# Starting 17 routed tiles of a mixture-of-experts layer before the last batch is routed

### What is the reference?

```python
def ffn(x):                                   # x is a normalized copy
    h = layernorm(x) * g1 + b1
    q, k, v = (h @ W for W in (Wq, Wk, Wv))   # 16 heads of 8
    x = x + softmax(q @ k.T / sqrt(8)) @ v @ Wo
    m = layernorm(x) * g2 + b2
    probs = softmax(m @ Wg)                   # 8 experts
    wts, idx = top_k(probs, 2)
    wts = wts / sum(wts)
    y = [gelu(m @ W1[e] + b1[e]) @ W2[e] + b2[e] for e in range(8)]
    return x + sum(wts[k] * y[idx[k]] for k in range(2))

x = x + 0.5 * ffn(layernorm(x))
x = x + retention(layernorm(x))
x = x + 0.5 * ffn(layernorm(x))
```

### Which lines change?

Whatever the inputs are, 3 batches route 6144 rows, and at least 17 tiles of 256 rows of single experts are full by then. A first list, made in the last attention group from the counts of three batches, holds 17 full tiles; `mix` starts on it after attention. The last batch's routing steps are placed between the iterations of `mix` (`LATE_AT`, `late_work`); its residual, norm statistics and normalized rows move from GpSimd to VectorE. A second list holds the other 22 tiles, and their row loads wait for the last scatters. In PSUM, the late steps use banks 0 and 1, a tile's turned rows share the bank of its up product, and the order of an iteration on TensorE is up, turn of the next tile, down. The ring of outgoing tiles grows from 4 to 8.

The core of the diff:

```diff
+EARLY = -(-(2 * (TOK - SEQ) - EXPERTS * (SLOTS - 1)) // SLOTS)
+REST = MOE_TILES - EARLY
...
-NY = 4
+NY = 8
...
+    if g == GROUPS - 1:
+        jobs[1] = ("cnt",)
+        jobs[14] = ("cx", CHUNKS - 2)
...
-TAIL = (("cx", CHUNKS - 2), ("cx", CHUNKS - 1), ("wo", CHUNKS - 2), ("wo", CHUNKS - 1), ("zt", CHUNKS - 2),
-        ("zt", CHUNKS - 1), ("lg", CHUNKS - 2), ("lg", CHUNKS - 1), ("pre", BATCH - 1), ("cnt",))
+LAST = CHUNKS - 1
+LATE = (("wo", LAST - 1), ("cx", LAST), ("wo", LAST), ("zt", LAST - 1), ("lg", LAST - 1), ("zt", LAST),
+        ("lg", LAST), ("pre", BATCH - 1), ("cnt",))
+LATE_AT = {0: LATE[2:3], 1: LATE[3:4], 2: LATE[4:5], 3: LATE[5:6], 4: LATE[6:7], 7: LATE[7:9]}
...
+                    if i == EARLY:
+                        sp.wait_ge(list_ready, 2 * layer + 2)
                     e = sp.value_load(listed[0:1, 0, i:i + 1], min_val=0, max_val=EXPERTS - 1)
                     sp.dma_start(wt[n % NWT][:, :], w[bass.ds(e, 1), :, :].rearrange("o p n -> (o p) n")
                                  ).then_inc(wt_loaded[n % NWT], 16)
                     if i == 0:
-                        for half in range(2):
-                            sp.wait_ge(scattered[half], 16 * 2 * KT * (layer * BATCH // 2 + BATCH // 2))
+                        sp.wait_ge(scattered[0], 16 * 2 * KT * (2 * layer + 2))
+                        sp.wait_ge(scattered[1], 16 * 2 * KT * (2 * layer + 1))
+                    if i == EARLY:
+                        sp.wait_ge(scattered[1], 16 * 2 * KT * (2 * layer + 2))
                     sp.dma_start(xt[n % NWT][:, :, :], rows_dram[bass.ds(row_of(i), SLOTS), :].rearrange(
                         "(p h) d -> p h d", h=2)).then_inc(xt_loaded[n % NWT], 16)
...
+            def root(layer, c):
+
+                n = layer * CHUNKS + c
+                pool.wait_ge(ln_ready, n + 1)
+                pool.wait_ge(zn2_ready, n)
+                chain.link(pool.tensor_scalar(var2[:, :], mv2[:, :, 1], EPS, None, ALU.add))
+                pool.tensor_tensor(rs2[:, :], var2[:, :], inverse_root[:, :], ALU.pow).then_inc(root_ready, 1)
+
             def send(layer):
 
+                b = BATCH - 1
+                root(layer, LAST - 1)
+                root(layer, LAST)
+                pool.tensor_scalar(zn2[:, b % 2, :, :, AT_PLACE],
+                                   tab[:, C_DEST:C_DEST + 2 * KT].rearrange("p (k t) -> p k t", k=2),
+                                   float(2 * layer * TOK + b), None, ALU.add).then_inc(row_ready, 2)
                 for i in range(MOE_TILES):
+                    if i == 5:
+                        add_before(layer, b)
+                    if i == 6:
+                        pool.wait_ge(copied, 2 * (layer + 1))
+                        scatter(layer, b, range(KT))
...
+                late_aside(layer, ("cx", LAST))
                 for i in range(MOE_TILES):
+                    if i == 6:
+                        expo(layer, BATCH - 1)
                     n = layer * MOE_TILES + i
...
+                    for job in LATE_AT.get(i, ()):
+                        if job[0] != "wo":
+                            late_aside(layer, job)
+                    if i in (1, 3):
+                        copy_rows(layer, LAST - 1 if i == 1 else LAST)
...
+            def residual(layer, c):
+
+                i = late(layer, ("wo", c))
+                if c == LAST - 1:
+                    chain.need()
+                dve.wait_ge(late_filled, i + 1)
+                wide = wide_x[c]
+                ins = dve.tensor_tensor(wide, wide, ps[:, i % 2, :], ALU.add)
+                ins.then_inc(late_taken[i % 2], 1)
+                dve.wait_ge(late_taken[i % 2], i // 2 + 1)
+                for j in range(4):
+                    last = dve.bn_stats(st2[:, j, :], wide[:, j * D:(j + 1) * D])
+                chain.link(last)
+                for j in range(4):
+                    last = dve.bn_aggr(mv2[:, j, :], st2[:, j, :])
+                last.then_inc(ln_ready, 1)
+                xs = x[:, c * 512:(c + 1) * 512]
+                dve.scalar_tensor_tensor(out=xs, in0=wide, scalar=0.5, in1=xs, op0=ALU.mult,
+                                         op1=ALU.add).then_inc(x_halved, 1)
+
+            def rows_out(layer, c):
+
+                b = BATCH - 1
+                dve.wait_ge(root_ready, 2 * layer + c - LAST + 2)
+                dve.wait_ge(ln_ready, layer * CHUNKS + c + 1)
+                if c == LAST - 1:
+                    dve.wait_ge(scattered[b % 2], 16 * 2 * KT * (2 * layer + 1))
+                for j in range(4):
+                    last = dve.tensor_scalar(zn2[:, b % 2, 0, c % 2 * 4 + j, 0:D], wide_x[c][:, j * D:(j + 1) * D],
+                                             mv2[:, j, 0:1], rs2[:, j:j + 1], ALU.subtract, ALU.mult)
+                last.then_inc(zn2_ready, 1)
+
+            def late_work(layer, i):
+
+                b = BATCH - 1
+                if i == 0:
+                    residual(layer, LAST - 1)
+                if i == 1:
+                    rows_out(layer, LAST - 1)
+                    residual(layer, LAST)
+                if i == 2:
+                    rows_out(layer, LAST)
+                steps = {4: (0, 2), 5: (2, 9), 6: (9, 17), 7: (17, 21), 8: (21, 27)}
+                for k in range(*steps.get(i, (0, 0))):
+                    gate_step(layer, b, k)
+                if i == 8:
+                    list_counts(layer)
+                if i == 9:
+                    list_rest(layer)
...
+            def list_early(layer):
+
+                dve.wait_ge(s_taken, S_SLOT[layer, "cnt"] + 1)
+                tiles_of(C_FULL, ALU.is_ge)
+                running(n_of)
+                expert, row = expert_rows(EARLY, n_of)
+                dve.tensor_copy(listed[:, 0, 0:EARLY], expert)
+                dve.tensor_copy(listed[:, 1, 0:EARLY], row).then_inc(list_ready, 1)
+                chain.link(dve.tensor_tensor(low, ends, n_of, ALU.subtract))
+                dve.tensor_scalar(low, low, float(EARLY), None, ALU.min)
+                chain.link(dve.tensor_scalar(ends, ends, float(EARLY), None, ALU.min))
+                chain.link(dve.tensor_tensor(used, ends, low, ALU.subtract))
+
+            def list_counts(layer):
+
+                j = late(layer, ("cnt",))
+                dve.wait_ge(late_taken[j % 2], j // 2 + 1)
+                tiles_of(C_STEPS, ALU.is_gt)
+                dve.tensor_tensor(ahead[:, 0:e - 1], n_of[:, 0:e - 1], used[:, 1:e], ALU.subtract)
+                chain.link(dve.tensor_tensor(to_do, n_of, used, ALU.subtract))
+                running(to_do)
+
+            def list_rest(layer):
+
+                expert, row = expert_rows(REST, ahead)
+                chain.link(dve.scalar_tensor_tensor(out=row, in0=used[:, 0:1].broadcast_to([1, REST]),
+                                                    scalar=float(SLOTS), in1=row, op0=ALU.mult, op1=ALU.add))
+                dve.tensor_copy(listed[:, 0, EARLY:MOE_TILES], expert)
+                dve.tensor_copy(listed[:, 1, EARLY:MOE_TILES], row).then_inc(list_ready, 1)
...
                 for i in range(MOE_TILES + 1):
                     if i + 1 < MOE_TILES:
                         take_turned(i + 1)
                     if i >= 1:
                         take_down(i - 1)
+                    late_work(layer, i)
...
+                pe.wait_ge(s_taken, S_LAST[layer])
+                late_aside(layer, ("wo", LAST - 1))
                 turn_context(layer, GROUPS - 1, 1)
-                for job in TAIL:
-                    aside(layer, job)
+                late_aside(layer, ("cx", LAST))
+
...
-                        pe.wait_ge(mx_ready, n - 1)
+                        pe.wait_ge(gelu_done, FB * (n - 1))
                     for h in range(2):
-                        last = pe.transpose(ps[:, 6 + n % 2, h * P:(h + 1) * P], xt[n % NWT][:, h, 0:D], ident)
+                        last = pe.transpose(ps[:, 2 + 2 * (n % 2), h * P:(h + 1) * P], xt[n % NWT][:, h, 0:D], ident)
...
-                pe.wait_ge(s_taken, S_LAST[layer])
                 pe.wait_ge(max_taken, M_LAST[layer])
                 turn_in(0)
                 for i in range(MOE_TILES + 1):
+                    if i < MOE_TILES:
+                        up(i)
                     if i + 1 < MOE_TILES:
                         turn_in(i + 1)
-                    if i < MOE_TILES:
-                        up(i)
                     if i >= 1:
                         down(i - 1)
+                    for job in LATE_AT.get(i, ()):
+                        late_aside(layer, job)
```

More of the change, by code:

```diff
@@ L70 @@
 C_STEPS = C_BASE + EXPERTS
-C_UPTO = C_STEPS + REGION // SLOTS
+C_FULL = C_STEPS + REGION // SLOTS
+C_UPTO = C_FULL + REGION // SLOTS
 C_TILE = C_UPTO + EXPERTS * EXPERTS
@@ L136, in score_slots @@
                     order += [(layer, "s", g, s, 2), (layer, "s", g, s, 3)]
-        order += [(layer,) + job for job in TAIL]
     return {key: i for i, key in enumerate(order)}
@@ L158 @@
```

(148 more changed lines are left out.)

17 lines of the change are left out of this document (10 added, 7 removed).

### Where does the old version spend its time?

The page is one execution under the profiler, slowest core; times in us unless marked ns, Lnnn a source line. Parts: engine busy times, 40 slices in busy tenths (PEclk is TensorE's granted clock), DMA queues, the critical chain, the costliest instruction groups (busy, mean ns, idle before and its releaser), DMA issues.

```text
span 2092.2 us, 41607 instructions
## 1 busy us (share of the span) xinstructions
PE 1758.4 (84%) x15688; PEld 770.3 (37%) x15688; DVE 1499.4 (72%) x2301; ACT 1384.7 (66%) x2719; POOL 686.3 (33%) x1062
## 2 busy tenths in 40 slices
PE   2799999999999971998474899999999999944994
PEld 1122232233223231998361222233232232324884
DVE  4889989988999902343456899889989999512434
ACT  1389988888888860443231689888988888832441
POOL 1130152354043065445020210440542332264443
PEclk8599999999999995999695799999999999966997
DMA  3222322211110001665201110110111100004676
GB/s 112 72 97 82 131 91 82 89 39 36 30 38 18 3 22 58 213 218 174 81 0 61 33 41 24 33 32 19 52 33 32 36 28 11 13 11 148 219 218 199
DMA packets 82964, 153.04 MB, mean 73 GB/s; under 512 B 19472, under 2 KB 46608, under 8 KB 82768
## 3 DMA queue, kind: packets, MB, share of 16 engines
q1 hardware_dynamic: 73680, 131.66, 19.6%
q0 software_dynamic: 9088, 18.76, 2.5%
HBM read 93.92 MB, written 56.44 MB: 72 GB/s over the span
## 4 chain that ended last, share of the span: by engine, by line
PE 52%; DVE 22%; ACT 10%; DMA 5%; issue 4%; POOL 4%; SPq 2%; POOLq 0%; DVEq 0%; ACTq 0%
DVE nmax L906 17%; PE ps L1357 16%; PE ps L1328 10%; ACT pbuf L762 8%; PE ps L1342 7%; PE ps L1424 4%; PE ps L1436 4%; DMA xt<-rows_scratch 3%; PE ps L1232 3%; PE ps L1261 1%; POOL rows_scratch L592 1%; ACT ct L740 1%; PE ps L1293 1%; DMA qkv<-y_scratch 1%; PE ps L1279 1%
## 5 line engine op out<-in xcount | busy, mean ns | idle before, releaser
L906 DVE TENSOR_REDUCE nmax<-ps 128x2 f32<-128x1024 f32 x1024 | 1191.7, 1215 | 134.4 <-PE ps L1342 133.0
L762 ACT ACTIVATE pbuf<-ps 128x512 f32<-128x512 f32 x2048 | 1106.8, 597 | 177.9 <-PE ps L1328 159.6
L1357 PE MATMUL ps<-pbuf,vst 128*32 128x256 f32 x8192 | 656.7, 393 | 18.2 <-ACT ct L740 18.2
L1342 PE MATMUL ps<-ks,qs 48*128 48x512 bf16 x2048 | 413.1, 398 | 75.2 <-DVE nmax L906 38.7
L1328 PE MATMUL ps<-qs,ks 51*128 51x512 bf16 x2048 | 413.6, 391 | 0.5
L1357 PEld LDWEIGHTS ps<-pbuf,vst 128*32 128x32 f32 x8192 | 163.7, 108 | 381.5 <-issue 238.6
L1328 PEld LDWEIGHTS ps<-qs,ks 51*128 51x128 bf16 x2048 | 104.5, 93 | 413.6 <-ACT pbuf L762 338.8
L516 POOL CAST nm<-negm 128x16 bf16<-128x16 f32 x64 | 13.1, 204 | 740.0 <-DVE negm L914 738.9
L784 ACT ACTIVATE mh<-ps,wt 128x256 f32<-128x256 f32 x312 | 126.1, 470 | 167.6 <-PE ps L1424 167.4
L602 POOL DMA_INDIRECT y_scratch<-ysb,goes x156 | 149.3, 957 | 181.3 <-DVE ysb L1126 157.0
L1342 PEld LDWEIGHTS ps<-ks,qs 48*128 48x128 bf16 x2048 | 101.2, 95 | 173.2 <-DVE nmax L906 106.4
(11 more groups left out here) (170 smaller groups left out, 1288.3 us busy)
## 6 DMA issues: line engine op xcount, KB each, us to landing
wt<-in_w SPq DMA_DIRECT2D x78, 578.0 KB
rows_scratch<-wt SPq DMA_DIRECT2D x52, 417.5 KB, 4.5
part_scratch<-qkv SPq DMA_DIRECT2D x32, 384.0 KB, 2.6
ks<-part_scratch SPq DMA_DIRECT2D x384, 32.0 KB
qs<-part_scratch SPq DMA_DIRECT2D x384, 32.0 KB
xt<-rows_scratch SPq DMA_DIRECT2D x78, 130.0 KB
qkv<-y_scratch SPq DMA_DIRECT2D x16, 512.0 KB, 7.2
y_scratch<-ysb,goes POOLq DMA_INDIRECT x156
```

The source lines that it names most:

```text
L762: act.activation(pbuf[:, step % 3, u, :], ps[:, s_bank(i), :], ACT.Exp, scale=SCALE).then_inc(s_taken, 1)
L906: dve.tensor_reduce(nmax[:, half, kh, 4 * j + 2 * u:4 * j + 2 * u + 2], ps[:, bank:bank + 2, :], AX.X, ALU.max, negate=True).then_inc(max_ ...
L1342: last = mm(ps[:, bank + hb, :], qs[G % 3][rows, pair, first:first + P], ks[G % 3][rows, pair, kh * 512:kh * 512 + 512], start=True, stop= ...
L1357: last = mm(ps[32 * u:32 * u + 32, PV_BANK, cut], vst[G % 2][:, s % 8, u, :], pbuf[:, (G * 16 + s) % 3, u, cut], start=(s % 8 == 0 and par ...
```

### How long did it take before?

| | |
|---|---|
| median of 3 runs | 2090.37 us |
| profiled execution | 2094.03 us, span 2092.2 us |
| TensorE busy (matmul) | 1758.4 us, 84% |
| VectorE busy | 1499.4 us, 72% |
| ScalarE busy | 1384.7 us, 66% |
| GpSimd busy | 686.3 us, 33% |
| DMA | 153.04 MB, 73 GB/s mean |

### What did the forecast say?

Nothing works in parallel between attention and the routed tiles; after that TensorE sets the pace. Gain 138 + 3 - 2 x (4 + 5 + 8) = about 107 us, so 1984 us expected, between 1962 and 2012.

### Faster or slower?

New time over old: 0.9476, so faster.

The changed kernel takes 1979.99 us (median of 4 runs, 1979.01 to 1984.06) where the kernel before took 2091.99 us in the runs beside it: a ratio of 0.9476, 95% interval 0.9464 to 0.9487 (the medians by themselves divide to 0.9465), 112 us less. The profiled execution has a span of 1977.9 us.

A forecast was written before the change was run, and what follows sets the result against it.

The forecast's parts named there:

- What leaves the path: Between attention and the first routed product: all but about 4 us of turning goes, so 65 us a layer leave.
- Slow start at half clock: First routed products after attention: they lose their slow start, 3.62 us at half the granted clock, under 2 at full.
- TensorE's late products inside the loop: Last batch's projection, turns, logits and counts take TensorE's time inside the loop of routed tiles: about 5 us a layer.
- TensorE waiting for VectorE in the second to fourth tile: VectorE takes residual and normalization, some 20 us over ten tiles; TensorE waits for it in order, about 8 us.
- What the loop gives back: Loop of routed tiles: late products about 5 us a layer and waits for VectorE about 8 come back.
- A tile of 3.85 us: Routed tiles: TensorE sets the pace, 26 matmuls and about 3.85 us a tile; 17 tiles are about 65 us.
- Table changes hide in ScalarE's slack: Late routing inside the loop: the exponential's two table changes hide mostly in ScalarE's slack.
- The scatters end some 67 us after the start: GpSimd under the tiles: scatters take 20 us and end some 67 us after the start, close before tile 17 needs them.
- The doubled ring absorbs the sends: Outgoing tiles: the doubled ysb ring absorbs the sends that queue behind the scatters on GpSimd.
- The way to a slower kernel: Tile's turn shares its predecessor's up-product bank; if overlap breaks, 5.6 us a tile, 137 us more, about 2120; slower 0.03.

### Why was the prediction right?

The forecast was 1984 us, between 1962 and 2012; the kernel before took 2091.99 us and the changed one 1979.99. The main cause of the outcome is that the routed tiles no longer wait for the last batch's routing: the gap on TensorE between attention and the first routed product fell from 69.3 to 3.7 us in the first layer and from 68.6 to 2.9 us in the second (the latter counted from the turn of the last context). That the overlap does most of it was shown by taking it away: with all of the change but with the routing and its scatters finished ahead of the first tile, the kernel took 2053.01 us against 2089.38 before; with only the scatters under the tiles 2006.64; with all of it 1979.99.

The mechanism that was forecast is the one that the runs show. Two of its steps missed: where TensorE waits inside the loop, and what the loop had cost before. Each step in turn, with figures from the two traces:

- *What leaves the path, 65 us a layer.* Measured 65.6 and 65.7. Right. The prediction gave all of it to the early start. With the routing finished ahead of the tiles, 36 us of gain were left over, from the chain that is shorter with VectorE making the normalized rows (12.0 us after attention instead of 26.3) and from the changed loop. The forecast took the whole gap off at once, so this changes its explanation and not its number. No run hides the old, longer chain under the tiles, so what the rebuilt steps add once there is overlap stays open.
- *Slow start at half clock, about 1.5 us a layer.* Right: the first up product took 1.99 us at a granted clock of 1.00 (2.4 GHz), right behind attention. Before, it took 3.62 us at 0.50 (1.2 GHz), behind a gap in which TensorE was busy for 11.5 of 69 us. The Trainium skill (TensorE: Matmul & The Clock Gate, "What's actually happening") says that the default state is throttled and activity releases it. These two products agree with that.
- *TensorE's late products inside the loop, about 5 us a layer.* Measured from start to start in the first layer: 1.00 for the projection, 0.46 and 0.44 for the turns, 0.82 and 0.81 for the logits, 0.66 for places and counts, 4.2 us in all. Nearly right.
- *TensorE waiting for VectorE in the second to fourth tile, about 8 us a layer.* This term was mis-sized and misplaced. In the first layer the waits for the residual and the normalized rows were 1.23 and 2.53 us, 3.8 us together: VectorE's own work for the two is 7.4 us and not the 20 that the prediction named (0.68, 0.87, 0.38, 0.66 and 1.11 us, twice; the gate and the list are the rest). Counting tiles from 0, another 2.21 us came at tile 8, where TensorE waits for GpSimd's running sums (seven small additions, 1.93 us), and 0.90 us at tile 10, where VectorE works out the places and the tile counts before it takes a turned tile. Behind the wait at tile 8 the clock fell: from that tile's up product to the next it took 5.48 us instead of 3.74, 1.7 us lost. With the 0.61 us that tile 17 waited for its rows, all waits and the clock together are 9.2 us. That the total is close to the 8 us forecast is luck: more than half of it stands where the prediction had nothing.
- *What the loop gives back: 13 us a layer for late products and waits, less 1.5 for the slow start.* Measured 8.2 and 7.6 us net. Thirty-nine tiles at 3.74 us are about 146 us, so the first layer's loop after (160.3 us) has 14 us beside them, but the loop before (152.1 us) had 6: its slow first product, and 3.2 us in six waits for rows from DRAM (5.1 us in seven in the second layer). The prediction counted the slow product and put the waits at nothing. With the routing finished ahead of the tiles and the rest of the change in place, the loop took 148.6 us and had none of them, so their end belongs to the changed loop and not to the overlap. For both layers the loop gives back 15.8 us where 23 were forecast. This is the main part of the difference between the forecast gain of 107 us and the 112 measured.
- *A tile of 3.85 us.* A reading that was off: it came from a stretch of 70 us that runs past the loop's end (988.49) and holds two waits for rows. A tile is 3.74 us, so 17 tiles are 63.6 us and not 65, and 78 tiles of 5.6 us would have cost 145 us more and not 137. The forecast time does not rest on it.
- *Table changes hide in ScalarE's slack.* Right: two loads of 1.28 us stood at 797.04 and 799.12, and TensorE has no wait in the neighbouring tiles. The Trainium skill (ScalarE: Activation LUTs, "What ACT_TABLE_LOAD costs") gives 1.28 us for the load and 1.38 more for a drain. The trace agrees on the load and shows no such drain: the first load began 0.02 us after the gelu ahead of it, and the exponential 0.02 us after the load.
- *The scatters end some 67 us after the start, and 17 tiles cover them.* Measured 68.3, with 0.61 us of waiting at tile 17. Seventeen bare tiles are 63.6 us and would not reach that far; with the late products and the waits between them, tile 17 comes 74.3 us after the start, and the last scatter's landing and the row load fall into the time up to there. With 12 tiles in the first list and 27 in the second the kernel took 2017.93 us, so the margin is really used up.
- *The doubled ring absorbs the sends.* Right: with 4 buffers for outgoing tiles instead of 8 the kernel took 2005.30 us, and VectorE waited 14.54 us a layer for one to come free.
- *The way to a slower kernel: a tile's turn shares a bank with its predecessor's up product, and an iteration takes 5.6 us.* It didn't come: from one up product to the next it is 3.74 us in the undisturbed tiles after the change (1.89 for up, 0.38 turn, 1.95 down, overlapping a little), as before. The turned rows are taken by VectorE in 0.54 us while the down product runs for 1.95.

### What carries over to other kernels?

Where a serial chain of small steps stands between two busy stages, look for the part of the next stage whose inputs are already certain, and count it against the chain's own length: here the 17 tiles and the late steps between them lasted 74.3 us, and the chain and its scatters 68.3, with the last rows' way through DRAM still to come. Then look at what queues behind the chain on each engine: the sends behind sixteen scatters found no free buffer in a ring of 4, and 25 us of the gain were gone; a ring of 8 was enough. To credit an overlap, build the same kernel with the overlap taken out: here a third of the gain was still there. Such a share depends on which part is put in first: no run here hid the old, longer chain.

### What did the runs show of the hardware?

In a busy loop TensorE's clock fell behind a short wait, and not behind a longer one. Busy time in stretches of the kernel after; the columns are PE, PEld, DVE, ACT, POOL with their instructions, then the granted clock, the DMA share and GB/s:

```profile
776.00:781.00 5.00, 2.47 (x22) 2.31 (x21) 3.46 (x12) 0.71 (x2) 0.00 (x0) 1.00 0.06 15
800.00:807.90 7.90, 5.69 (x44) 5.27 (x43) 6.55 (x29) 3.59 (x9) 3.57 (x12) 1.00 0.60 201
807.90:816.00 8.10, 8.10 (x43) 7.20 (x44) 2.07 (x9) 2.86 (x9) 1.96 (x2) 0.79 0.31 106
...
808.50:809.00 0.50, 0.50 (x5) 0.47 (x4) 0.00 (x0) 0.35 (x2) 0.39 (x1) 1.00 0.62 176
...
809.50:810.00 0.50, 0.50 (x2) 0.38 (x2) 0.00 (x0) 0.04 (x1) 0.50 (x1) 0.50 1.03 351
...
813.00:814.00 1.00, 1.00 (x11) 1.00 (x10) 0.00 (x0) 0.00 (x0) 0.00 (x0) 1.00 0.00 0
```

The wait of 2.53 us at 777.8 left the clock at full (2.4 GHz), and the up product behind it took 1.89 us. The wait of 2.21 us at 805.7 was followed by a mean of 0.79, a mix of 1.2 and 2.4 GHz, and an up product of 3.00 us. The fall came only after TensorE had gone on: it ran again from 807.88, still at 1.00 until 809.0, and was at 0.50 from 809.5 until after 812. The second layer did the same (2.43 us, then 3.17). So a wait of two to three microseconds can have a price that isn't in the row of the wait, here 1.7 us. That the wait is the cause is inferred from this order of events in both layers; no run takes the wait away alone.

A small GpSimd operation on 128x4 values (the variance plus epsilon) took 0.23 us in the kernel before, with VectorE idle, and 0.56 us after, while VectorE ran a 128x512 operation beside it. It ended 0.08 us after that operation both times in the first layer. That the one held up the other fits this, but no run here tests it.
